# Twenty-six unread TensorE products at the start of each sublayer of a twelve-sublayer decoder

### What does this kernel compute?

```python
def _layernorm(x, axis=-1, eps=1e-05):
    m = jnp.mean(x, axis=axis, keepdims=True)
    v = jnp.var(x, axis=axis, keepdims=True)
    return (x - m) / jnp.sqrt(v + eps)

x = _layernorm(x + _L0_attn_ref(x, ...), axis=-1)
x = _layernorm(x + _L0_xattn_ref(x, ctx_1024, ...), axis=-1)
x = _layernorm(x + _L0_ffn_ref(x, ...), axis=-1)
...
x = _layernorm(x + _L3_ffn_ref(x, ...), axis=-1)
```

### What does the change do?

A helper issues `n` products of the bf16 identity with itself, 128 columns each, into the first 128 columns of a PSUM bank; nothing reads them. `Opening.turn` calls it with 26 when it is about to transpose group 0, into the bank of that group, so that the real transposes overwrite it. `choose` of the clustered attention calls it with 26 and bank 0 at its beginning. The first sublayer (whose `Start` has a `turn` of its own), the second block of the biased cross-attention (opened plain), the quantised feed-forward and the last layer norm have none.

```diff
+    def keep_clock(self, pe, bank, n):
+
+        for _ in range(n):
+            self.nc.tensor.matmul(self.PS[:, bank, 0:128], self.ident16[:], self.ident16[:], start=True, stop=True)
+
...
     GROUPS, PER = 4, NB // 4
     BY_POOL = 3
+    BESIDE = 26
...
     def turn(self, pe, groups):
         m = self.m
         if not self.plain:
+            if 0 in groups:
+                m.keep_clock(pe, self.banks[0], self.BESIDE)
             for g in groups:
                 pe.wait_ge(self.normed.sem, self.normed.at(0, g))
...
                 def choose():
+                    m.keep_clock(pe, 0, opening.BESIDE)
                     pe.wait_ge(key_hot.sem, key_hot.at(0))
                     opening.loaded(pe)
```

### Where does the old version spend its time?

The page is one execution under the profiler, slowest core; times in us unless marked ns, Lnnn a source line. Parts: engine busy times, 40 slices in busy tenths (PEclk is TensorE's granted clock), DMA queues, the critical chain, the costliest instruction groups (busy, mean ns, idle before and its releaser), DMA issues. The chain is left out here.

```text
span 1896.2 us, 35241 instructions
## 1 busy us (share of the span) xinstructions
PE 1534.0 (81%) x13387; PEld 1113.5 (59%) x13407; DVE 1159.1 (61%) x2865; ACT 844.1 (45%) x2039; POOL 429.3 (23%) x500
## 2 busy tenths in 40 slices
PE   6898388699898999995999988999999889553016
PEld 3666254466556777774888864666666557442014
DVE  3887846588585455554666646634443479576663
ACT  2885234399423655552555544522222278232003
POOL 3442324432001244444222220000000143200022
PEclk9998579799897999997999998999999989755558
DMA  3000100100201000001200000000000000322100
GB/s 81 2 3 4 30 0 1 35 2 2 67 1 45 2 2 1 2 2 42 94 2 1 2 21 1 1 0 1 1 1 0 25 2 3 55 36 35 36 9 23
DMA packets 45929, 31.78 MB, mean 17 GB/s; under 512 B 22512, under 2 KB 41793, under 8 KB 45249
## 3 DMA queue, kind: packets, MB, share of 16 engines
q1 hardware_dynamic: 44897, 29.14, 6.3%
q10 hardware_dynamic: 864, 0.39, 0.1%
HBM read 25.32 MB, written 4.19 MB: 16 GB/s over the span
## 5 line engine op out<-in xcount | busy, mean ns | idle before, releaser
L1913 ACT ACTIVATE sub_act_g<-psum 128x512 f32<-128x512 f32 x160 | 95.1, 597 | 294.2 <-PE psum L1873 294.1
L1938 DVE TENSOR_TENSOR sub_hid<-sub_act_g,psum 128x512 f32<-128x512 f32 x160 | 109.7, 686 | 172.9 <-ACT sub_act_g L1913 171.9
L1883 PEld LDWEIGHTS psum<-sub_experts_d,sub_hid 128*128 128x128 f32 x1280 | 165.5, 191 | 77.0 <-issue 61.7
L1883 PE MATMUL psum<-sub_experts_d,sub_hid 128*128 128x128 f32 x1280 | 170.7, 277 | 7.0 <-DVE sub_hid L1938 6.8
L1872 PE MATMUL psum<-all_XT,sub_experts_g 128*128 128x512 f32 x320 | 168.4, 608 | 2.0 <-DVE sub_hid L1938 2.0
L185 POOL TENSOR_SCALAR all_X<-all_X,sub_norm_st 128x128 f32<-128x128 f32 x44 | 37.1, 853 | 582.2 <-DVE sub_norm_st L169 571.5
L1873 PE MATMUL psum<-all_XT,sub_experts_u 128*128 128x512 f32 x320 | 166.1, 601 | 0.0
L616 ACT ACTIVATE sub_P<-psum,sub_less 128x128 f32<-128x128 f32 x384 | 104.8, 391 | 18.0 <-DVE sub_less L685 18.0
L492 PE MATMUL psum<-all_ident,sub_P 128*128 128x128 f32 x768 | 106.6, 283 | 7.2 <-ACT sub_PT L604 3.6
L1873 PEld LDWEIGHTS psum<-all_XT,sub_experts_u 128*128 128x128 f32 x320 | 62.0, 194 | 78.7 <-issue 78.7
L492 PEld LDWEIGHTS psum<-all_ident,sub_P 128*128 128x128 f32 x768 | 85.8, 143 | 27.8 <-issue 24.9
(11 more groups left out here) (490 smaller groups left out, 3646.6 us busy)
## 6 DMA issues: line engine op xcount, KB each, us to landing
sub_experts_g<-in_f_g SPq DMA_DIRECT2D x1, 2048.0 KB
sub_experts_u<-in_f_u SPq DMA_DIRECT2D x1, 2048.0 KB
sub_experts_d<-in_f_d SPq DMA_DIRECT2D x1, 2048.0 KB
all_X<-in_x SPq DMA_DIRECT2D x4, 256.0 KB, 4.5
dist_scratch<-sub_dist SPq DMA_DIRECT2D x4, 256.0 KB, 2.3
sub_gates<-gate_scratch SPq DMA_DIRECT2D x8, 128.0 KB, 2.7
out_x<-all_X SPq DMA_DIRECT2D x4, 256.0 KB
costs_scratch<-sub_cost_rows SPq DMA_DIRECT2D x29, 32.0 KB, 1.9
```

The costliest lines, as they stand in the source:

```text
L1883: last = mm(m.PS[:, 4 + e % 2, j * 128:(j + 1) * 128], hid[:, e % 2, c, j * 128:(j + 1) * 128], wd[:, chunks * e + c, :], start=(c == 0), ...
L1913: act.activation(act_g[:, n % 2, :], m.PS[:, 2 * (n % 2), :], ACT.Silu).then_inc(silued.sem, 1)
L1938: dve.tensor_tensor(hid[:, e % 2, u % chunks, :], act_g[:, n % 2, :], m.PS[:, 2 * (n % 2) + 1, :], ALU.mult).then_inc(freed.sem, 1)
```

### How fast was the old version?

| what | value |
|---|---|
| time, median of 3 runs (lowest to highest) | 1896.1 us (1893.52 to 1896.41) |
| the profiled execution: own time, span | 1898.34 us, 1896.2 us |
| mean granted TensorE clock, share of full | 0.886 |
| PE busy (matmul), share of the span | 1534.0 us, 81% |
| PEld busy (weight load) | 1113.5 us, 59% |
| DVE, ACT, POOL busy | 1159.1, 844.1, 429.3 us |

### Did it help?

About level: a run takes 0.41% less time than it did.

| what | before | after |
|---|---|---|
| time, median of 20 runs each (lowest to highest), us | 1896.51 (1893.52 to 1906.61) | 1888.89 (1886.02 to 1895.71) |
| ratio after to before, 95% interval | | 0.9959 (0.9947 to 0.9972) |
| the profiled execution: own time, span, us | 1898.34, 1896.2 | 1893.5, 1891.3 |
| its mean granted TensorE clock | 0.886 | 0.890 |

The kernel is faster by 0.41%, 7.6 us between the medians.

What follows compares the result with a forecast made beforehand. TensorE was taken as busiest overall, though waiting where the change acts. 0.4 us in four places, 1 to 1.5 in four, nothing in two: 6 to 7 us; after deductions and absorption about 4 us, 1892 us (1886 to 1898, 8 in 10).

Steps and rivals of the forecast that it cites:

- the 1.5 us that it took off for the linear attention: Linear attention: TensorE is already at work, so the 26 products stand in its queue and cost 1 to 1.5 us.
- the part that other engines were to absorb: Whole kernel: other engines absorb some of the gain, leaving about 4 us; no separate size given.
- the products cost nothing where TensorE waits: Start of the Sinkhorn experts: at full clock the 26 products take 1.6 us and fit into 2.7 us of free queue.
- The predicted delay of 0.5 us at half clock: Ahead of the transposes: at half clock the 26 products take about 3.2 us and hold the transposes up about 0.5 us.
- 0.4 us for the Sinkhorn experts: Transposes in the Sinkhorn experts: full clock saves only about 0.4 us, since VectorE's normalising also takes 3.42 us.
- 1 to 2 us for the logits of the decaying attention: Decaying attention's logits, 6.23 us at half pace: could give back 1 to 2 us where the clock holds.
- 1 to 2 us for the first products of the last feed-forward: Last feed-forward's GELU products, 4.75 us: could give back 1 to 2 us where the clock holds.

### Why was the prediction half right?

The prediction was 1892 us, about 4 us faster; measured were 1888.89 us against 1896.51 us, 7.6 us faster, ratio 0.9959 (0.9947 to 0.9972). The direction and the mechanism held, the size was half of the measured one, and the places were partly wrong. Added up before its deductions the forecast had 6 to 7 us; the 1.5 us that it took off for the linear attention, and the part that other engines were to absorb, did not show in the time. That its terms come so near to 7.6 us is partly luck, since some stood in the wrong stages.

**The main cause is the clock granted to TensorE behind the layer norms.** With the 26 products cut from 128 columns to 8, and nothing else changed, the gain was gone: ratio 1.0002 (0.9993 to 1.001), and the clock at the transposes of the Sinkhorn experts was 0.50, where with full products it was 1.00. The mean clock of a whole execution was 0.887 in the median with 8 columns, as in the kernel before on the same chip, and 0.896 with the whole change. Over the first 7.5 us of the Sinkhorn experts the clock was 1.00 in all six traces with full products there and 0.63 to 0.77 in the four without. The products in five places (golden experts, second cross-attention, Sinkhorn experts, alignment, last feed-forward) give all of the gain: 0.9951 (0.9937 to 0.9965) with these alone. The Trainium skill, "TensorE: Matmul & The Clock Gate", section "What's actually happening", says that the array is throttled by default and that activity releases it; the two kernels agree, 0.50 with 8 columns and 1.00 with 128.

**That the products cost nothing where TensorE waits: right.** They were put at 1.6 us at full and 3.2 us at half clock; 26 took 1.61 and 2.93 us. The predicted delay of 0.5 us at half clock did not come: in the last feed-forward the transposes began 2.75 us after the stage's beginning with the products at half clock, and 2.75 us without them. The Trainium skill, "TensorE: Matmul & The Clock Gate", section "Wait — 56ns, not 53.3ns?", gives 55.6 ns warm and 106.7 ns cold for 128 columns back to back; in the trace of after the starts of the 26 lie 55 to 56 ns apart in the Sinkhorn experts and, but for the first pair, 106 to 107 ns in the last feed-forward, so the trace agrees.

**That they cost 1 to 1.5 us in the linear attention: not shown in the time.** The queue was full there. In one trace with the products the transposes ended 6.88 us after the stage's beginning, in one without them 5.91 us, which is 0.97 us later; but without the products in this stage the ratio was 0.9962, not to be told from 0.9959 with them. The stage was 0.5 to 2 us longer in three traces with them; in the two longest the key products ahead of the new ones ran at half clock (5.37 us in place of 3.67 us), so that part is not their cost. In just these two traces the clustered and the biased cross-attention, which also have products, were 1.8 and 2.8 us longer as well, with more time at half clock; the three stages together took some 6.7 us more than in the traces without products there. Whether the products in these three early stages bring that about is open. With products in five or seven other places alone, none of the ten runs took over 1888.2 us, while 7 of the 20 runs of the whole change took over 1891 us; the two were not compared side by side on one chip.

**0.4 us for the Sinkhorn experts: the term that was mis-sized.** The prediction looked at their transposes only, which cannot run ahead of VectorE, and gave the router's logits behind them no term. In the trace of before these logits ran almost wholly at full clock (3.98 us). In other executions they did not: 6.83 us with the products of 8 columns, 5.11 us with full products in five places. Over the traces the stage is 2.2 us shorter on average, though with a wide spread: in the traces of before and after it is the same, 369.85 and 369.87 us. One trace had shown one position of the clock's steps; the stage had others.

**1 to 2 us for the logits of the decaying attention: wrong place.** With the products only in the decaying attention and the last self-attention the ratio was 0.9987 (0.9977 to 0.9997), and adding these two to the five useful places changed nothing that shows (0.9952 against 0.9951). The logits' narrow products (32 columns) took 6.88 us with the full products ahead and 6.87 us with the 8-column ones. The clock had come up to 0.83 over the transposes. But the last four transposes wait 1.96 us for VectorE, the clock was at 0.50 again when they ran, and it stayed there over the logits, though TensorE was busy throughout them. Products ahead of the first transposes did not reach across that second wait.

**1 to 2 us for the first products of the last feed-forward: right, at the low end.** The stage is 1.05 us shorter on average. In the alignment, which the prediction did not name, it is 1.36 us: its distance products begin 1.6 to 2.1 us behind the transposes, and a pair of them took 0.39 us with full products and 0.63 us with those of 8 columns.

**What the sum left out.** The five stages shorten by 5.7 us together (0.56 + 0.48 + 2.24 + 1.36 + 1.05 from the traces), while the kernel with these five is 8.0 us faster between medians. Where the rest lies is open. One candidate is a stage without products of its own: the decaying attention was 304.44 us long with the products in the three last places only, and 300.48 us with the golden experts' and the second cross-attention's as well. In the second trace it entered 0.8 us before a fall of the clock instead of together with it, and the next rise came 6 us earlier. That the stage's length goes with the position of the clock's steps is what these traces show. That products in an earlier stage move these steps, and so explain why three places gave 0.9983 and five 0.9951, is not shown: without full products in either stage one trace had 301.82 us, and with the golden experts' products one had 302.12 us. The kernels with three and with five places also ran on different chips, each against the kernel before on its own.

### What carries over to other kernels?

Unread products in a wait of TensorE cost nothing here, even at half clock, where 26 took 2.93 us and the transposes still began 2.75 us after the stage's beginning. They paid where products that the stage waits for came soon behind; they did not pay where TensorE had to wait again and the clock fell before the products that mattered. In this kernel 26 of 8 columns did nothing. With gains of half a per cent, a stage's length in one trace proves little, since the same stage without the change differed by up to 4 us from execution to execution; runs with the change in some of its places say where it works.

### What did the runs show of the hardware?

- The granted clock fell while TensorE's queue was fed: 26 products of 8 columns kept it busy 0.79 us of 1.98 us, and the clock was at 0.50 in the next 2 us; 26 of 128 columns (1.61 us of 2.01 us) kept 1.00 over the next 5.4 us.
- In the decaying attention TensorE was busy 6.70 of 6.70 us on products of 32 columns with f32 weights, at clock 0.50 throughout.
- The position of the clock's steps is a source of variation by itself. In six traces without products in the decaying attention its length went with the clock over its first 40 us: 304.4 and 304.5 us at 0.66, 301.8 and 302.1 us at 0.74, 300.5 us twice at 0.79.
